# Two 77-key cross attentions: dense queries and keys, three fp32r products for a score, row sums beside the values

### What is the reference?

```python
# L0x: layer norm of every head's q and k, then RoPE on q
q = _layernorm(q, qn_w, qn_b); k = _layernorm(k, kn_w, kn_b)
q = _apply_rope(q) * scale
attn = softmax(einsum('bhqd,bhkd->bhqk', q, k))
o = einsum('bhqk,bhkd->bhqd', attn, v)
return o.reshape(b, s, c) @ out_w.T + out_b
# L1x
att = softmax(einsum('bxhd,byhd->bhxy', q, k) * HEAD_DIM ** -0.5)
x = einsum('bhxy,byhd->bxhd', att, v).reshape(B, SQ, H)
return x @ Wout.T + bout
```

### What was edited?

Queries and keys are stored dense: 8 heads of 16 features in 128 partitions instead of 4 heads padded to 32. Keys are stored in two copies per group of 8 heads, in each of which the odd or the even heads' rows are zero, as a high part (`kh`), the rest (`kl`), and the rest with 1 in one row of each blank head (`km`). Queries have a high part and a rest (`qh`, `ql`). A score is three fp32r products. The negated maximum is put into a row of a blank head in a copy of the high queries (`shifted`). The values get a column block of ones, so a values product gives the row sums too; the results of two steps are turned to token order, divided there and turned back. The maxima get a PSUM bank of their own (`psT`) and the items two. In L1x the query items per batch go from four to two, the key items from eight to four. The diff, cut to its core:

```diff
-        qs = sb("qs", [P, 2, NST, S])
-        keys = sb("keys", [P, NST, KB])
+        keep = sb("keep", [P, 2])
+        one = sb("one", [P, 2])
+        others = sb("others", [P, 2])
+        qh = sb("qh", [P, 2, 2, S], F32R)
+        ql = sb("ql", [P, 2, 2, S], F32R)
+        shifted = sb("shifted", [P, 2, S], F32R)
+        kh = sb("kh", [P, 2, 2, KB + 2], F32R)
+        kl = sb("kl", [P, 2, 2, KB + 2], F32R)
+        km = sb("km", [P, 2, 2, KB + 2], F32R)
...
                 items = {(0, 0): [(("xT",), b + 1)],
-                         (1, 0): ([(("kT", b, 1), 0)] if b < 4 else []) + ([(("v", b // 2 + 1), 0)] if b % 2 else []),
+                         (0, 1): [(("qT", 0), b + 1)],
+                         (1, 0): ([(("kT", b, 1), 0)] if b < 2 else []) + ([(("v", b // 2 + 1), 0)] if b % 2 else []),
+                         (1, 1): [(("qT", 1), b + 1)],
                          (2, 0): [(("out", 0), b - 1)],
-                         (3, 0): [(("out", 1), b - 1)],
-                         (st, 1): [(("qT", st), b + 1)]}.get(at, [])
...
-            def out_low(o):
-                pool.wait_ge(o_high, o + 1)
-                pool.tensor_tensor(oT[:, 1, o % 2, :], oN[:, o % 2, :], oT[:, 0, o % 2, :], ALU.subtract).then_inc(o_low, 1)
+            def mark_keys(what, b):
+                if rope:
+                    pool.wait_ge(k_low, b + 1)
+                else:
+                    wait_taken(pool, what, b)
+                o, at = key_columns(what, b)
+                for par in range(2):
+                    last = pool.tensor_scalar(km[:, o, par, at], kl[:, o, par, at], one[:, par:par + 1], None, ALU.add)
+                last.then_inc(k_marked, 1)
...
-                    for st in range(NST):
-                        last = pe.transpose(ps[:, st * P:st * P + r],
-                                            kpad[0:r, 4 * st:4 * st + 4, :].rearrange("p h e -> p (h e)"), ident[:r, :r])
+                    for o in range(2):
+                        last = pe.transpose(ps[:, o * P:o * P + r], kd[0:r, 8 * o:8 * o + 8, :].rearrange("p h d -> p (h d)"),
+                                            ident[:r, :r])
                 elif what[0] == "kT":
                     for i in range(CT):
                         wait_taken(pe, ("cT", i // 2), 0)
                     pe.wait_ge(w_ready, 1)
-                    pe.wait_ge(w_zeroed, 4)
-                    st, at = what[1], slice(what[2] * CHUNK, (what[2] + 1) * CHUNK)
-                    last = terms(ps[:, 0:CHUNK], [(lambda a, c=c: wqk[:, a, c, 1, st, :, :].rearrange("p j e -> p (j e)"),
+                    o, at = what[1], slice(what[2] * CHUNK, (what[2] + 1) * CHUNK)
+                    last = terms(ps[:, 0:CHUNK], [(lambda a, c=c: wqk[:, a, c, 1, o * P:(o + 1) * P],
                                                    lambda a, c=c: cT[:, a, c, at]) for c in range(KD)])
                 elif what[0] == "qT" and rope:
                     pe.wait_ge(q_normed, b + 1)
-                    for r in range(2):
+                    for o in range(2):
                         for t in range(TT):
-                            h = 8 * what[1] + 4 * r
-                            last = pe.transpose(ps[:, r * S + t * P:r * S + (t + 1) * P],
-                                                qpad[:, t, h:h + 4, :].rearrange("p h e -> p (h e)"), ident[:])
+                            last = pe.transpose(ps[:, o * S + t * P:o * S + (t + 1) * P],
+                                                qd[:, t, 8 * o:8 * o + 8, :].rearrange("p h d -> p (h d)"), ident[:])
                 elif what[0] == "qT":
                     wait_taken(pe, ("xT",), b)
                     pe.wait_ge(w_ready, 2)
-                    pe.wait_ge(w_zeroed, 8)
-                    last = terms(ps[:, 0:S], [(lambda a, c=c: wqk[:, a, c, 0, what[1], :, :].rearrange("p j e -> p (j e)"),
+                    o = what[1]
+                    last = terms(ps[:, 0:S], [(lambda a, c=c: wqk[:, a, c, 0, o * P:(o + 1) * P],
                                                lambda a, c=c: xT[:, a, c, :]) for c in range(KD)])
...
+            def turn_top(n):
+                pe.wait_ge(s_max[0], n + 1)
+                pe.wait_ge(s_max[1], n + 1)
+                for t in range(TT):
+                    last = pe.transpose(psT[:, t * P:(t + 1) * P], top[:, n % 2, t, :], ident[:])
+                last.then_inc(top_ready, 1)
+            def turn_values(o):
+                pe.wait_ge(o_copied, o + 1)
+                for r in range(2):
+                    for t in range(TT):
+                        at = slice(r * S + t * P, r * S + (t + 1) * P)
+                        last = pe.transpose(psO[:, at], oE[:, at], ident[:])
+                last.then_inc(o_turned, 1)
+            def turn_back(o):
+                pe.wait_ge(o_norm, o + 1)
+                for t in range(TT):
+                    last = pe.transpose(psO[:, S + t * P:S + (t + 1) * P],
+                                        oM[:, 4 * t:4 * t + 4, :, :].rearrange("p j r d -> p (j r d)"), ident[:])
+                last.then_inc(o_back, 1)
...
             def scores_part(n, pair, t):
                 b, st = divmod(n, NST)
-                for j in (2 * pair, 2 * pair + 1):
-                    r = slice(32 * j, 32 * j + 32)
-                    last = pe.matmul(psS[:, j % 2, (TT * pair + t) * CTX:(TT * pair + t + 1) * CTX],
-                                     qs[r, b % 2, st, t * P:(t + 1) * P], keys[r, st, columns(b)], start=True, stop=True)
+                o, par = divmod(st, 2)
+                for k in range(3):
+                    for j in (2 * pair, 2 * pair + 1):
+                        r = slice(32 * j, 32 * j + 32)
+                        last = pe.matmul(psS[:, j % 2, (TT * pair + t) * WIDE:(TT * pair + t + 1) * WIDE],
+                                         (qh, ql, qh)[k][r, b % 2, o, t * P:(t + 1) * P],
+                                         (kh, kh, kl)[k][r, o, par, columns(b)], start=(k == 0), stop=(k == 2))
                 return last
             def turned_wait(n, half):
+                b, st = divmod(n, NST)
                 if half == 0:
                     pe.wait_ge(q_shifted, n + 1)
+                    pe.wait_ge(k_marked, keys_needed(b, st))
                 if n or half:
                     pe.wait_ge(p_exp, 2 * n + half)
             def turned_part(n, half):
                 b, st = divmod(n, NST)
-                for jj in range(2):
-                    r = slice(64 * half + 32 * jj, 64 * half + 32 * jj + 32)
-                    last = pe.matmul(psK[0:CTX, jj, 0:S], keys[r, st, columns(b)], qs[r, b % 2, st, :], start=True, stop=True)
+                o, par = divmod(st, 2)
+                for k in range(3):
+                    for jj in range(2):
+                        r = slice(64 * half + 32 * jj, 64 * half + 32 * jj + 32)
+                        moving = (qh[r, b % 2, o, :], ql[r, b % 2, o, :], shifted[r, n % 2, :])[k]
+                        last = pe.matmul(psK[0:WIDE, jj, 0:S], (kh, kh, km)[k][r, o, par, columns(b)], moving,
+                                         start=(k == 0), stop=(k == 2))
...
             def values(n):
                 b, st = divmod(n, NST)
-                par = st % 2
+                par, o = n % 2, n // 2
                 pe.wait_ge(p_exp, 2 * n + 2)
-                if par == 0 and n >= 2:
-                    pe.wait_ge(o_norm, n // 2)
+                if o:
+                    pe.wait_ge(o_low if par else o_norm, o)
+                if n == 0:
+                    pe.wait_ge(zeroed, 2)
                 wait_taken(pe, ("v", b // 2), 0)
                 for j in range(4):
-                    pe.matmul(psO[32 * j:32 * j + 32, 0:S],
-                              vs[0:CTX, b, 4 * (st // 2) + j, 2 * par:2 * par + 2, :].rearrange("p a e -> p (a e)"),
-                              pT[0:CTX, n % 2, j, :], start=(par == 0), stop=False)
-
-            def row_sums(n):
-                par = n % 2
-                if n == 0:
-                    pe.wait_ge(zeroed, 5)
-                for j in range(4):
-                    last = pe.matmul(psO[32 * j:32 * j + 32, S:2 * S], ones[0:CTX, par, :, :].rearrange("p a e -> p (a e)"),
-                                     pT[0:CTX, n % 2, j, :], start=False, stop=(par == 1))
-                last.then_inc(r_ready, 1)
+                    last = pe.matmul(psO[32 * j:32 * j + 32, par * S:(par + 1) * S],
+                                     vs[0:CTX, b, 4 * (st // 2) + j, 2 * par:2 * par + 2, :].rearrange("p a e -> p (a e)"),
+                                     pT[0:CTX, n % 2, j, :], start=True, stop=True)
+                last.then_inc(v_done, 1)
...
-                    act.activation(keys[:, :, b * P:b * P + r], ps.rearrange("p (n k) -> p n k", n=NST)[:, :, 0:r], ACT.Identity,
+                        act.wait_ge(columns_set, 2)
+                        act.wait_ge(masks_set, 5)
+                    else:
```

(151 more changed lines are left out.)

201 lines of the change are left out of this document (87 added, 114 removed).

### Where does the old version spend its time?

One profiled execution on the slowest core, in us unless ns is written; L12 is line 12 of the kernel. 1 busy time (PEld: TensorE's weight loads), 2 busy tenths in 40 slices (PEclk: granted clock), 3 DMA queues, 4 the chain that ended last, 5 costly groups with the idle time before them and its releaser, 6 DMA issues. The chain is left out here.

```text
span 2082.9 us, 41893 instructions
## 1 busy us (share of the span) xinstructions
PE 1790.5 (86%) x15668; PEld 1417.7 (68%) x15668; DVE 1178.9 (57%) x3027; ACT 1003.9 (48%) x2376; POOL 745.9 (36%) x680
## 2 busy tenths in 40 slices
PE   6888875899569999679999998599959995999994
PEld 5677764676358989556777776466547774788883
DVE  3656564576454645335555555456548772457774
ACT  5556552344234545445445555244436662356663
POOL 2334343776324233223333333211124442334443
PEclk9999997999679999889999999799859997999997
DMA  2000002000245252520000000201010415723334
GB/s 68 12 12 22 12 12 74 1 22 22 97 142 162 81 162 51 157 92 2 11 11 12 11 12 6 71 3 30 17 54 17 135 38 184 253 83 54 52 52 101
DMA packets 97872, 125.52 MB, mean 60 GB/s; under 512 B 8555, under 2 KB 84795, under 8 KB 97643
## 3 DMA queue, kind: packets, MB, share of 16 engines
q1 hardware_dynamic: 84378, 105.07, 15.3%
q0 software_dynamic: 13296, 17.77, 4.9%
HBM read 85.02 MB, written 39.89 MB: 60 GB/s over the span
## 5 line engine op out<-in xcount | busy, mean ns | idle before, releaser
L1876 POOL TENSOR_TENSOR L1a_probs<-L1a_probs,L1a_rinv 128x1024 f32<-128x1024 f32 x64 | 121.3, 1896 | 270.3 <-DVE L1a_rinv L2191 270.3
L1873 POOL TENSOR_TENSOR L0a_probs<-L0a_probs,L0a_rinv 128x256 f32<-128x256 f32 (+1 forms) x128 | 103.2, 828 | 186.9 <-DVE L0a_rinv L2191 186.9
L2183 DVE CUSTOM_DVE_ANT_0 L1a_sbias<-L1a_psS,L1a_bias 128x256 f32<-128x256 f32 x256 | 93.2, 420 | 109.2 <-PE L1a_psS L1984 109.1
L2136 ACT ACTIVATE L1a_probs<-L1a_sbias,L1a_nmx 128x256 f32<-128x256 f32 x256 | 126.5, 498 | 47.5 <-DVE L1a_nmx L2183 47.5
L2863 POOL DMA_INDIRECT moe_sums<-moe_y,moe_xg x39 | 83.0, 2129 | 134.7 <-DVE moe_y L3162 119.2
L2447 POOL DMA_INDIRECT ec_sums<-ec_yk,ec_token_at x32 | 59.1, 1845 | 189.9 <-ACT ec_yk L2568 185.0
L2136 ACT ACTIVATE L0a_probs<-L0a_sbias,L0a_nmx 128x128 f32<-128x128 f32 (+1 forms) x256 | 112.8, 444 | 28.9 <-DVE L0a_nmx L2183 28.9
L2633 DVE TENSOR_TENSOR ec_h<-ec_sg,ec_psU 128x512 f32<-128x512 f32 x64 | 43.9, 686 | 119.6 <-ACT ec_sg L2555 119.6
L2941 PE MATMUL moe_psY<-moe_wts,moe_hT 128*128 (+1 forms) x440 | 104.0, 379 | 0.8 <-ACT moe_hT L3008 0.8
L2480 PE MATMUL ec_psG<-ec_xs,ec_wt 128*128 128x512 f32 x384 | 99.0, 394 | 2.1 <-issue 2.1
L2183 DVE CUSTOM_DVE_ANT_0 L0a_sbias<-L0a_psS,L0a_later 128x128 f32<-128x128 f32 (+1 forms) x256 | 76.2, 354 | 42.9 <-PE L0a_psS L1981 42.5
(11 more groups left out here) (533 smaller groups left out, 5036.1 us busy)
## 6 DMA issues: line engine op xcount, KB each, us to landing
shelf<-in_L_ffn_w_gate SPq DMA_DIRECT2D x8, 1024.0 KB, 9.1
shelf<-in_L_ffn_w_up SPq DMA_DIRECT2D x8, 1024.0 KB, 12.8
ec_wd<-in_L_ffn_w_down SPq DMA_DIRECT2D x8, 1024.0 KB, 6.3
moe_rows<-blank SPq DMA_DIRECT2D x1, 5070.0 KB, 19.4
moe_xg<-moe_rows SPq DMA_DIRECT2D x39, 130.0 KB, 2.1
moe_wts<-in_L_ffn_e_gate SPq DMA_DIRECT2D x8, 512.0 KB, 9.7
moe_wts<-in_L_ffn_e_up SPq DMA_DIRECT2D x8, 512.0 KB, 9.7
moe_wts<-in_L_ffn_e_down SPq DMA_DIRECT2D x8, 512.0 KB, 9.8
```

Of the source, the lines that this page charges most:

```text
L1873: last = pool.tensor_tensor(v, v, bcast(rinv[:, r, :, t], 2, KEYS[t]), ALU.mult)
L1876: last = pool.tensor_tensor(v, v, bcast(rinv[:, r, :, :].rearrange("p h t -> p (h t)"), 2, S), ALU.mult)
L2136: ins = act.activation(probs[:, r, j, at], sbias[:, g % 2, j, at], ACT.Exp, bias=nmx[:, r, j, t:t + 1], scale=-1.0, accum_out=sums[:, r, j ...
L2183: last = dve.tensor_tensor_reduce(out=sbias[:, g % 2, j, at], in0=psS[:, slot + j, at], in1=added, scale=-1.0, scalar=LARGE, op0=ALU.add, ...
```

### How long did it take before?

| | |
|---|---|
| median of 3 runs | 2097.26 us (2095.69 to 2097.96) |
| profiled execution | 2084.63 us, its span 2082.9 us, granted clock 0.935 |
| TensorE busy | 1790.5 us (86%) |
| VectorE, ScalarE, GpSimd busy | 1178.9 us (57%), 1003.9 us (48%), 745.9 us (36%) |
| first scores of L0x, last division of L0x | 357.4 us, 545.4 us |
| first scores of L1x, last division of L1x | 1347.5 us, 1514.5 us |
| L0x, 400 to 500 us: TensorE, VectorE, ScalarE, GpSimd busy | 97.80, 69.48, 49.80, 78.34 us |

### What did the forecast say?

TensorE was taken as the limit in both loops. L0x about 0, L1x -12 us and -3.5 us for its keys, fronts 2 us saved and 3 us added: together about -14 us, so 2084 us, between 2066 and 2107.

### Faster or slower?

The kernel now needs 3.2% more time.

The changed kernel takes 2164.84 us (median of 9 runs) against 2098.07 us for the kernel before on the same chips: ratio 1.0317, 95% interval 1.0291 to 1.0344, so about 67 us slower. The profiled execution of the changed kernel took 2184.44 us and its span 2182.5 us; it is longer than each of the nine runs behind the median (2153 to 2176 us), as the profiled execution of the kernel before, 2084.63 us, is shorter than each of its ten (2093 to 2103 us). So stage lengths show where the time went and overstate how much the median moved.

What follows compares the result with a forecast made beforehand.

Steps and rivals of the forecast that it cites:

- The sum per step: TensorE's added and removed time per step: L0x about 0, L1x about -0.38 us, so -12 us over 32 steps.
- A half step of 18 products instead of 12 records: Scores and turned scores in both loops: 0.61 us rising to 0.75, so 0.28 us more per step.
- Row sums gone: Both loops: eight half-products removed that hold TensorE for 0.56 us per step.
- transposes added: Both loops: four transposes of the values, half as many back every second step; 0.35 us more per step allowed.
- query projections halved in L1x: L1x loop: two of four query projections per batch dropped, saving 0.45 us per step.
- The heads of the stages: Stage fronts: weight splits without strides save perhaps 2 us; masked keys in three copies add about 3 us.
- The way to the other side: Both loops: fp32r product of 78 columns costs a full fp32 one, +32 us, about 2113; chance slower by over 0.2% 0.25.

### Why was the prediction wrong?

The forecast was 2084 us, 14 us faster, and the measured time is 2164.84 us against 2098.07, 67 us slower and outside the range of 2066 to 2107.

**The main cause.** In the changed kernel every first score, the one that only gives the row maximum, is three fp32r products in place of one fp32 product. With them, beside the rest of the change, TensorE's granted clock falls to its lower level for a large part of both loops. Mean clock in the L0x loop: 0.97 before, 0.72 after; in L1x: 0.98 and 0.67. The loops grew from 172.9 to 219.0 us and from 152.0 to 193.5 us. With only these scores back in one fp32 product the kernel took 2109.18 us (ratio 1.0071, interval 1.0025 to 1.0118), so about 50 of the 67 us hang on them. With the turned scores alone back in fp32 it stayed at 2163.57 us. With both in fp32 it took 2096.07 us (ratio 0.9967). The other way round, the three products put into the kernel before, with nothing else changed, made it 2138.61 us (ratio 1.0157), and about half of these 34 us is longer half steps at full clock. By the ratios, the rest of the change alone is worth -7 us, the three products alone 33 us, and both together, with the turned scores in fp32, 68 us: some 40 us come only when they stand together.

What the lower clock costs is estimated from one profiled execution of each kernel, as a loop's length times the share of the clock that it lacked:

| kernel | median us | lost in L0x, L1x, us |
|---|---|---|
| before | 2098.07 | 5, 3 |
| before, first scores as three fp32r products | 2138.61 | 20, 16 |
| changed, all scores in fp32 | 2096.07 | 34, 16 |
| changed, first scores in fp32 | 2109.18 | 47, 18 |
| changed, turned scores in fp32 | 2163.57 | 48, 47 |
| changed | 2164.84 | 61, 64 |

In L1x the loss goes when the first scores are back in fp32. In L0x more than half of it stays with no fp32r score at all, so there the rest of the change (dense layout, transposes, masked keys) has a large part, which no run takes apart.

**The step that failed.** The sum per step (0 us for L0x, -0.38 us for L1x) was made of durations at full clock, before and after, with no term for the clock, neither in the sum nor among its rivals. Both levels can be seen in the trace of the changed kernel: one half step of L1x takes 0.80 us at full clock (2.4 GHz) and another, of the same products, 1.38 us at the lower level (1.2 GHz). By the estimate above the two loops lost 125 us this way, and 8 before. The kernel before kept full clock through the middle of both loops, and that was taken for granted for other products.

**What held, point by point.**
- A half step of 18 products instead of 12 records was put at 0.75 us, between 0.69 and 0.92. Measured at full clock: 0.80 us. Over 64 half steps in each of two stages that is 6 us off. What sets it was not seen: the first scores go in six turns 0.11 us apart, whether they have 78 or 128 columns, and with one fp32 product for each the half step was back at 0.61 us (1453.37 to 1453.98).
- Row sums gone, transposes added, query projections halved in L1x: by length times clock the loops would last 158 and 130 us at full clock, from 168 and 149. That is 29 us less, and 19 if TensorE's idle time does not scale with the clock, against about 15 us less in the sum. So the saving was there, but only at full clock. The transposes, put at 0.35 us per step, take about 0.36.
- The heads of the stages were put at 1 us longer net. From the load of the first tokens to the first score, L0x went from 30.6 to 31.8 us and L1x from 16.9 to 14.8 us, so 0.9 us shorter net.
- The way to the other side was named with 2113 us (2084 and its 32 us are 2116): a short fp32r product would cost as much as a full fp32 one, and a half step 1.0 us. The right products, the wrong mechanism: the half step at full clock was 0.80 us, near the 0.75 of the sum.

**Rivals.** The changed kernel turns the maxima after the second half step, and TensorE waits for the shifted queries, 9.1 us in L1x. With the turn put where it was before, those waits were gone, 6 us of others came in their place, and the kernel took 2170.85 us at about the same clock. More telling is the kernel with the first scores alone in fp32: in 90 us of its L1x loop it waited 11 times for the shifted queries, up to 0.9 us, at a clock of 1.00, while 90 us of the changed kernel with 5 such waits ran at 0.65. So in L1x these waits do not explain the fall. For L0x no run shows this.

The Trainium skill, page "TensorE: Matmul & The Clock Gate", section "Part 1: The HAM clock gate", says that "the default state is throttled, and activity releases the throttle". If activity is read as the busy time of the profile, the measurements go against it: the kernel with both scores in fp32 kept full clock from 1410 to 1420 us at 85% busy, while the changed kernel was 93% busy at full clock from 1450 to 1460 us and fell to 0.70 and then 0.50 in the two stretches of 10 us that followed.

**What stays open.** Which property of these products lets the clock fall. Their column count is not it (128 columns in place of 78: 2167.96 us). That they use 32 of 128 rows and leave half the row groups idle is not shown; a run meant to fill the row groups together did not change the overlap (half step 0.79 us) and so did not test it. With a single fp32r product for each first score the time was 2106.47 us, at clocks of 0.76 in both loops and with less work, so fewer such products help partly through the work. Open too is which part of the rest of the change adds to the fall, and why L0x stayed at 0.82 with all scores in fp32, 17.0 us longer than before. Its longer waits (10.7 us in all for the row maxima, 4.3 before) stand beside it, with no run to tell.

### What carries over to other kernels?

A sum of durations at full clock holds only while the clock holds. So a change that swaps the kind of TensorE's products needs a term for it and a wider range; here the lower clock added 40 to 50% to what the loops would last at full clock. Read the granted clock of each stage before anything else when a result is off. A product whose result needs little accuracy, like a row maximum that only shifts an exponential, should not be split into three: with one for each first score and the rest of the change kept, the kernel took 2106.47 us in place of 2164.84.

### What did the runs show of the hardware?

- Two fp32r products of 32 rows by 128 weights in two row groups take a turn of 0.11 us at full clock, with 78 moving columns as with 128. In L1s, where all four row groups have a product of 256 columns, the four go through in 0.12 us, as two turns of the changed kernel show (those of the other two row groups stand between):

```profile
1677.18 0.31 PE L1448 MATMUL L1s_psS<-L1s_qkh,L1s_qs 32*128 32x256 f32 x2
...
1677.30 0.31 PE L1448 MATMUL L1s_psS<-L1s_km,L1s_qs 32*128 32x256 f32 x2
```

- TensorE can be 93% busy at full clock and lose it in the next 10 us, and keep full clock for 90 us at 87% busy, in the same stage of two variants that differ in the first scores' products alone.
- The time of an execution goes with its mean granted clock. Runs of the changed kernel reach from 2153.05 us at 0.894 to 2175.68 us at 0.883, and 16 runs of the kernel before from 2083.53 us at 0.935 to 2106.1 us at 0.925.
